# Attention units of one batch and four heads, with the scores finished by VectorE alone

**Profile.** The page is one execution under the profiler, slowest core; times in us unless marked ns, Lnnn a source line. Parts: engine busy times, 40 slices in busy tenths (PEclk is TensorE's granted clock), DMA queues, the critical chain, the costliest instruction groups (busy, mean ns, idle before and its releaser), DMA issues.

```text
span 912.9 us, 15758 instructions
## 1 busy us (share of the span) xinstructions
PE 876.6 (96%) x5228; PEld 772.9 (85%) x5228; DVE 635.1 (70%) x1170; ACT 523.4 (57%) x1214; POOL 477.3 (52%) x313
## 2 busy tenths in 40 slices
PE   6999999899999997999999999999999999997798
PEld 5878888687888887999999999999999999996777
DVE  6887777887666645666666766666667766678684
ACT  6556765657666536655666566566566655655110
POOL 0354444543554416656655676675566567666132
PEclk9999999999999999999999999999999999999899
DMA  8867777578787775645444544544444455441001
GB/s 277 310 248 270 264 262 271 185 276 319 281 300 276 298 277 218 230 164 191 151 145 178 187 164 164 190 174 151 172 173 158 161 190 190 155 165 59 1 23 70
DMA packets 50332, 181.11 MB, mean 198 GB/s; under 512 B 5616, under 2 KB 10352, under 8 KB 41456
## 3 DMA queue, kind: packets, MB, share of 16 engines
q1 hardware_dynamic: 50288, 180.56, 53.9%
HBM read 111.33 MB, written 69.21 MB: 198 GB/s over the span
## 4 chain that ended last, share of the span: by engine, by line
PE 82%; DVE 11%; ACT 3%; issue 2%; POOL 1%; DMA 1%; SPq 0%; DVEq 0%; ACTq 0%; POOLq 0%
PE Vb L1266 7%; PE Vb L1268 7%; PE Vb L1267 7%; PE Sb L1420 5%; PE Sb L1275 4%; PE Sb L1277 4%; PE Sb L1276 4%; PE Ab L1434 4%; PE Ob L1266 3%; PE Ob L1267 3%; PE Ob L1268 3%; PE Kb L1266 3%; PE Kb L1267 3%; PE Kb L1268 3%; PE QP L1408 3%; PE Ab L1275 2%
## 5 line engine op out<-in xcount | busy, mean ns | idle before, releaser
L460 POOL TENSOR_TENSOR bms<-bm,small_s 128x512 f32<-128x512 f32 x64 | 83.7, 1308 | 179.8 <-ACT small_s L651 179.8
L1266 PE MATMUL Vb<-v_hi,c_lo 128*128 128x256 f32 (+1 forms) x528 | 158.9, 301 | 2.1 <-DVE c_lo L825 1.8
L400 POOL TENSOR_TENSOR w_lo<-w_raw,w_hi 128x1280 fp32r<-128x1280 f32 x29 | 86.0, 2965 | 129.6 <-ACT w_hi L529 129.6
L1267 PE MATMUL Vb<-v_lo,c_hi 128*128 128x256 f32 (+1 forms) x528 | 150.1, 284 | 0.0
L1268 PE MATMUL Vb<-v_hi,c_hi 128*128 128x256 f32 (+1 forms) x528 | 150.1, 284 | 0.0
L974 DVE TENSOR_TENSOR s_sb<-Sb,bms 128x512 f32<-128x512 f32 x64 | 44.2, 691 | 105.8 <-POOL bms L460 105.8
L529 ACT ACTIVATE P_hl<-QP 128x512 fp32r<-128x512 f32 x64 | 38.3, 599 | 137.3 <-PE QP L1408 137.3
L665 ACT ACTIVATE p_exp<-s_sb,negmax 128x128 f32<-128x128 f32 x256 | 99.0, 391 | 11.8 <-DVE negmax L976 11.8
L1266 PEld LDWEIGHTS Vb<-v_hi,c_lo 128*128 128x128 f32 x528 | 101.6, 192 | 2.5 <-issue 2.0
L1267 PEld LDWEIGHTS Vb<-v_lo,c_hi 128*128 128x128 f32 x528 | 102.0, 193 | 0.1
L1268 PEld LDWEIGHTS Vb<-v_hi,c_hi 128*128 128x128 f32 x528 | 101.6, 192 | 0.0
(11 more groups left out here) (285 smaller groups left out, 2581.9 us busy)
## 6 DMA issues: line engine op xcount, KB each, us to landing
qk_units<-unit_out SPq DMA_DIRECT2D x128, 512.0 KB, 3.3
qk<-qk_units SPq DMA_DIRECT2D x64, 1024.0 KB, 4.8
w_raw<-wqk SPq DMA_DIRECT2D x31, 512.0 KB, 4.4
v_raw<-wv SPq DMA_DIRECT2D x16, 512.0 KB, 5.6
o_raw<-wo SPq DMA_DIRECT2D x16, 512.0 KB, 5.7
stage<-ctxT SPq DMA_DIRECT2D x8, 256.0 KB, 6.4
acc<-x SPq DMA_DIRECT2D x2, 1024.0 KB, 6.7
bias_sb<-bias SPq DMA_DIRECT2D x32, 64.0 KB, 5.2
```

Of the source, the lines that this page charges most:

```text
L400: pool.tensor_tensor(w_lo[:, n % 2, 0:5, :], w_raw[:, n % 2, 0:5, :], f32(w_hi[:, n % 2, 0:5, :]), ALU.subtract).then_inc(w1_lo, 1)
L460: pool.tensor_tensor(bms[:, :, :], bm[:, :, :], small_s[:, :, :], ALU.add).then_inc(bms_done, 1)
L1266: pe.matmul(dst, w_lo, m_hi, start=start, stop=False)
L1267: pe.matmul(dst, w_hi, m_lo, start=False, stop=False)
```

**Old kernel.**

- Time, median of 3 runs: 916.3 us (916.01 to 919.16)
- The profiled execution's own time: 914.73 us
- Its span: 912.9 us
- TensorE matmul busy: 876.6 us (96%)
- VectorE busy: 635.1 us (70%)
- ScalarE busy: 523.4 us (57%)
- GpSimd busy: 477.3 us (52%)
- Mean granted TensorE clock: 0.991
- DMA over the span: 181.11 MB, 198 GB/s
- Chain that ended last: PE 82%, DVE 11%, ACT 3%, issue 2%

**Computes.**

```python
def _rmsnorm(x, weight):
    return x * jax.lax.rsqrt(jnp.mean(jnp.square(x), axis=-1, keepdims=True) + EPS) * weight

def _L0_xattn_ref(hidden_states, key_value_states, attention_mask, position_bias, ln_weight, w_q, w_k, w_v, w_out):
    x = _rmsnorm(hidden_states, ln_weight)
    h_q = (x @ w_q.T).reshape(b, lq, H, DH)                  # H = 32, DH = 128
    h_k = (key_value_states @ w_k.T).reshape(b, lk, H, DH)
    h_v = (key_value_states @ w_v.T).reshape(b, lk, H, DH)
    score = jnp.einsum('bqhd,bkhd->bhqk', h_q, h_k) + position_bias[None]
    m = attention_mask[:, None]
    score = jax.nn.softmax(jnp.where(m, score, -jnp.inf), axis=-1)
    score = jnp.where(m, score, 0.0)
    attn = jnp.einsum('bhqk,bkhd->bqhd', score, h_v).reshape(b, lq, H * DH)
    return hidden_states + attn @ w_out.T

def _L0_ffn_ref(x, base_W, base_b, router_W, router_b, A, B, expert_map):   # 8 experts of rank 16
    base_out = jnp.einsum('btd,od->bto', x, base_W) + base_b
    probs = jax.nn.softmax(jnp.einsum('btd,nd->btn', x, router_W) + router_b, axis=-1)
    topk_p, topk_i = jax.lax.top_k(probs, E)
    onehot = (expert_map[topk_i][..., None] == jnp.arange(E)).astype(x.dtype)
    w = jnp.einsum('btk,btke->bte', topk_p, onehot)
    h = jnp.einsum('btd,erd->bter', x, A)
    return base_out + jnp.einsum('bter,eor->bto', h * w[..., None], B) * SCALING

x = x + jnp.tanh(g_xattn[0]) * _L0_xattn_ref(_layernorm(x), ctx_4096, mask_BxSxS2_bk0, ...)
x = x + jnp.tanh(g_ffn[0]) * _L0_ffn_ref(_layernorm(x), ...)
```

**Modification.** The 64 units are cut another way: a unit is one batch and four heads, so eight groups of eight units replace sixteen groups of four. The V product of a unit is one tile of 512 columns, the output tile of a batch sums four heads in PSUM, and V and output weights are loaded and split for four heads (the split goes by quarters). `qk_units` has another layout, from which a unit is loaded. VectorE adds bias and mask (which GpSimd still sums) and then both halves of `Sb`; ScalarE's copy `small_s` and GpSimd's sum `bms` are gone. In the last group the gated sum, the statistics and the first tiles of the layer behind attention are spread over the units, and the order of the work behind the last unit is new. Buffers in SBUF are laid out anew, and the PSUM banks of V, output and the last layer are chosen anew.

```diff
+HU = 4
+GROUPS = H // HU
+UNITS = B * GROUPS
+LAST = UNITS - B
...
+            def load_wv(g, q):
+                reached(sp, v_done, B * (g - 1))
+                sp.dma_start(v_raw[q][:, :, :], wv[g, :, :, :]).then_inc(ld_wv, 16)
+            def load_wo(g, q):
+                reached(sp, o_done, B * (g - 1))
+                sp.dma_start(o_raw[q][:, :, :], wo[g, :, :, :]).then_inc(ld_o, 16)
+            def load_bias(g, q):
+                reached(sp, bm_done, B * (g - 1))
+                sp.dma_start(bias4[:, q, :, :], bias[g, :, :, :]).then_inc(ld_bias, 16)
+            def load_unit(g, b):
+                sp.dma_start(f32(qk[:, b % 2, :, :, :]).rearrange("p h a k -> p (h a) k"),
+                             qk_units[2 * g + b // BH, :, :, b % BH, :]).then_inc(ld_qk[b % 2], 16)
...
+                    if not (last and b >= B - 2):
+                        sp.wait_ge(scores_done, B * g + b + 1)
+                        load_unit(g + (b + 2) // B, (b + 2) % B)
+                    if b == 0 and not last:
+                        load_wv(g + 1, 1 - q)
+                    if b == 1 and not last:
+                        load_bias(g + 1, 1 - q)
+                    if b == 3 and not last:
+                        load_wo(g + 1, 1 - q)
+                    if last and b == 0:
+                        for j in range(2):
+                            sp.dma_start(x_again[:, j, :], x[:, j, :]).then_inc(ld_x2[j], 16)
+                        sp.wait_ge(v_done, LAST)
+                        sp.dma_start(loraR_raw, loraR).then_inc(ld_lora, 16)
+                        sp.dma_start(loraB_raw, lora_B).then_inc(ld_loraB, 16)
+                    if last and b >= 2:
+                        sp.wait_ge(f_u, b - 1)
+                        sp.dma_start(x_again[:, b % 2, :], x[:, b, :]).then_inc(ld_x2[b % 2], 16)
+                    if last and b == 3:
+                        sp.wait_ge(o_done, LAST)
                         sp.dma_start(base_raw[:, :, :], baseT).then_inc(ld_base, 16)
-                        sp.dma_start(x_again[:, :, :], x[:, 0:BH, :]).then_inc(ld_x2[0], 16)
-            for g in range(2):
-                group(g)
-            with sp.Fori(2, G - 2) as g:
-                group(g)
-            for g in range(G - 2, G):
-                group(g)
-            sp.wait_ge(f_u, BH)
-            sp.dma_start(x_again[:, :, :], x[:, BH:B, :]).then_inc(ld_x2[1], 16)
+            group(0, 0)
+            with sp.Fori(0, GROUPS // 2 - 1) as pair:
+                for k in range(2):
+                    group(2 * pair + 1 + k, 1 - k)
+            group(GROUPS - 1, 1)
...
+            def bias_and_mask(g, b, q):
+                reached(pool, first_sum_done, B * g + b)
+                if b == 0:
+                    pool.wait_ge(ld_bias, 16 * (g + 1))
+                if isinstance(g, int) and g == 0 and b == 0:
                     pool.wait_ge(mask_done, 1)
-                    pool.wait_ge(m_done[3], J(JOBS - 1))
-                one = bias_sb[:, p, :].rearrange("p (a k) -> p a k", a=1)
-                pool.tensor_tensor(bm[:, :, :], maskneg[:, half * BH:(half + 1) * BH, :],
-                                   one.broadcast_to([P, BH, S]), ALU.add).then_inc(bm_done, 1)
-            def a_remainder(u, half, p):
+                pool.tensor_tensor(bm[:, :, :], bias4[:, q, :, :], maskneg[:, b:b + 1, :].broadcast_to([P, HU, S]),
+                                   ALU.add).then_inc(bm_done, 1)
...
-            def step(g, s, q):
-                t = 4 * g + s
-                first, last = (isinstance(g, int) and g == n for n in (0, G - 1))
-                reached(pool, s_done, t)
-                pool.wait_ge(small_s_done, t + 1)
-                pool.wait_ge(bm_done, t + 1)
-                pool.tensor_tensor(bms[:, :, :], bm[:, :, :], small_s[:, :, :], ALU.add).then_inc(bms_done, 1)
-                if not (first and t < 2):
-                    a_remainder(t - 2, ((s - 2) % 4) // 2, s % 2)
-                if not (last and s == 3):
-                    bias_and_mask(g + (s == 3), (s + 1) % 4)
-                if s == 1 and not last:
-                    split_wv_lo(g + 1, 1 - q)
-                if s == 2:
-                    split_wo_lo(g, q)
-                if last and s < 2:
-                    late_low(s, w_base_lo[:, 2 * s:2 * s + 2, :], base_raw[:, 2 * s:2 * s + 2, :],
-                             w_base_hi[:, 2 * s:2 * s + 2, :])
-                if last and s == 3:
-                    late_low(2, v_lo[LORA_V][:, :, 0:RW], v_raw[:, :, 0:RW], v_hi[LORA_V][:, :, 0:RW])
+                pool.tensor_tensor(lo, raw, f32(hi), ALU.subtract).then_inc(f_w_lo, 1)
+            def late_root(j):
+                h, i = j // BH, j % BH
+                pool.wait_ge(f_stat, j + 1)
+                pool.tensor_tensor(rstd[:, h, i:i + 1], rstd_in[:, h, i:i + 1], half_neg[:, 0:1],
+                                   ALU.pow).then_inc(f_rstd, 1)
+            def step(g, b, q):
+                t = B * g + b
+                first, last = (isinstance(g, int) and g == n for n in (0, GROUPS - 1))
+                if not (first and b < 2):
+                    a_remainder(t - 2, b % 2)
+                if last and b >= BH:
+                    late_root(b - BH)
+                if b < B - 1:
+                    bias_and_mask(g, b + 1, q)
+                elif not last:
+                    bias_and_mask(g + 1, 0, 1 - q)
+                if b == 0 and not first:
+                    split_wo_lo(g, q, 3)
+                if not last and 1 <= b <= 4:
+                    split_wv_lo(g + 1, 1 - q, b - 1)
+                if not last and b >= 5:
+                    split_wo_lo(g + 1, 1 - q, b - 5)
...
-            def small_scores(u):
-                act.wait_ge(scores_done, u + 1)
-                reached(act, bms_done, u)
-                if isinstance(u, int) and u == 0:
-                    act.wait_ge(c12_done, J(JOBS - 1))
-                act.activation(small_s[:, :, :], Sb[:, :, 1, :], ACT.Copy).then_inc(small_s_done, 1)
-            def attention_hi(u, half, p):
+                high(o_hi[q][:, k, :], o_raw[q][:, k, :], wo_hi_done)
+            def attention_hi(u, r):
                 act.wait_ge(pv_done, u + 1)
-                high(by_batch(A_hi[:, half, p, :]), Ab[:, :, 0, :], a_hi_done)
+                reached(act, o_done, u - 1)
...
+            def v_evict_hi(u, b, last):
+                act.wait_ge(v_done, u + 1)
+                reached(act, pv_done, u - 1)
+                high(V_hi[:, b % 2, :, :], heads(v_bank(u, b, last)), v_hi_done)
...
+            def step(g, b, q):
+                t = B * g + b
+                first, last = (isinstance(g, int) and g == n for n in (0, GROUPS - 1))
+                if not (first and b < 2):
+                    attention_hi(t - 2, b % 2)
+                if last and b >= 6:
+                    y_hi(b - 6)
+                if not (first and b < 2):
                     small_attention(t - 2)
-                if not (first and t < 1):
+                if b == 0 and not first:
+                    split_wo_hi(g, q, 3)
+                if not last and 1 <= b <= 4:
+                    split_wv_hi(g + 1, 1 - q, b - 1)
+                if not last and b >= 5:
+                    split_wo_hi(g + 1, 1 - q, b - 5)
+                if last and b == 1:
+                    act.wait_ge(ld_lora, 16)
+                    late_high(loraR_hi, loraR_raw)
+                if last and b == 2:
+                    act.wait_ge(ld_loraB, 16)
+                    late_high(w_loraB_hi, loraB_raw)
+                if last and b >= 4:
+                    act.wait_ge(ld_base, 16)
+                    late_high(w_base_hi[:, b - 4, :], base_raw[:, b - 4, :])
+                if not (first and b < 1):
                     probs_hi(t - 1)
-                if first and s == 0:
-                    v_piece_hi(1, 1)
                 exponentials(t)
-                if not (last and s == 3) and not (first and s == 0):
-                    v_piece_hi(t + 1, (s + 1) % 4)
-                if s == 0 and not last:
-                    split_wv_hi(g + 1, 1 - q)
-                if s == 1:
-                    split_wo_hi(g, q)
-                if last and s == 0:
-                    act.wait_ge(ld_base, 16)
-                if last and s < 2:
-                    late_high(w_base_hi[:, 2 * s:2 * s + 2, :], base_raw[:, 2 * s:2 * s + 2, :])
-                if last and s == 2:
-                    act.wait_ge(ld_lora, 16)
-                    late_high(v_hi[LORA_V][:, :, 0:RW], v_raw[:, :, 0:RW])
+                v_evict_hi(t, b, last)
...
             def scores(u):
                 reached(dve, exp_done, u)
-                dve.wait_ge(bms_done, u + 1)
-                dve.tensor_tensor(s_sb[:, :, :], Sb[:, :, 0, :], bms[:, :, :], ALU.add).then_inc(s_done, 1)
+                dve.wait_ge(scores_done, u + 1)
+                dve.wait_ge(bm_done, u + 1)
```

(302 more changed lines are left out.)

500 lines of the change are left out of this document (183 added, 317 removed).

**Estimate beforehand.** The prediction took TensorE as the bound where the change acts longest, and summed 916.3 - 5 (loop) - 2 (start of attention) - 3 (end) = 906 us, between 895 and 917 us.

**Effect.** The edit saved 1.7% of the run time.

The changed kernel took 902.04 us (median of 4 runs, 901.11 to 903.47) against 917.13 us for the kernel before on the same chip. The ratio is 0.9834, with a 95% interval from 0.981 to 0.9859: 15 us less. The profiled execution has a span of 900.8 us against 912.9 us, so the traces hold 12.1 us of it. The other 3 us are in no trace: the profiled execution of the kernel before took 914.73 us, 2.4 us less than the median, and that of the changed kernel 902.75 us, 0.7 us more.

The account below looks back on a forecast made before the run.

Parts of the forecast that it names:

- 5 us less in the loop: V product on TensorE: 12 matmuls of 512 columns replace 24 of 256, saving 0.08 us a unit, about 5 us in 64.
- 2 us less at the start of attention: TensorE idles 3.3 us of ten, waiting for a chain that loses a copy and slow sum, gains one VectorE pass: 2 us.
- 3 us less in the end: Gated additions spread, one for each unit, but statistics, y and its split added to the same units: 3 us taken off.
- both idle stretches of TensorE in the end: TensorE idle 3.9 and 4.2 us of ten, partly at clock 0.76, behind gated additions in one run, three in 4.77 us.
- the step that the prediction did see: In the end, gated additions that come in one run are spread, one for each unit; the end was given 3 us.
- the score part lies off the path: Where the change acts longest, ScalarE's lost copy and GpSimd's lost sum of 1.30 us are off the path; TensorE is the bound.
- The strongest way to the other side: Last four units: VectorE gets some 4 us more each, paces TensorE by 2 us a unit; 922 us; chance of slower 0.12.

**Why the prediction was right, and where its sum was not.**

The prediction said 906 us, from three terms: 5 us less in the loop, 2 us less at the start of attention and 3 us less in the end. The kernel took 902.0 us against 917.1, ratio 0.9834. The direction and the range held, one term was right, one had the wrong sign and one was too small by a factor of three. That the sum still came within 4 us is luck: in the traces the term for the start is 7.4 us off to the one side and the term for the end 7.1 us off to the other.

**The main cause is the end.** The prediction gave it 3 us, for gated additions spread over the units. From the moment when TensorE transposes the probabilities of unit 59 (of units 0 to 63) to the last instruction the trace has 91.0 us where it had 101.1, 10.1 us less and with 1.5 us of matmuls more in it. The step that failed was to put both idle stretches of TensorE in the end, 3.9 and 4.2 us of ten, to one run of VectorE, and not to ask when a batch is finished. Behind 850 us the kernel before waits for something else: 2.4 us for the normalised input of the next layer and 2.6 us for its low part, and neither wait is left in the changed kernel. With units of four batches and one head, four batches wait for the second unit of the last group and four for the last unit; with units of one batch and four heads, each unit ends one batch. The gated sum of the first batch starts at 805.8 us instead of 844.9 us, so its statistics, transposes and splits run while TensorE still has attention matmuls. The changed kernel with that layer's work for batches 0 to 3 put behind the last unit took 909.9 us (ratio 0.9943), its last stretch 98.5 us instead of 91.0: the early start of the layer is worth 7.5 us of the 10.1, shown. That it is the shape of the units which lets it start early, and not only the new order of the work, is read from the code and was not tried. The kernel before with the first four of its eight gated additions spread, one for each unit, took 913.6 us against 917.0 (ratio 0.997), its last stretch 3.0 us shorter: the step that the prediction did see was sized well for these four, it just was not the main one. The two parts can overlap, and each was measured in another kernel, so their sum is no proof that nothing else counts.

**The clock follows the same waits.** In the kernel before TensorE idles 5.8 us between 830 and 850 us at granted clock 0.91, and then works at 0.83 up to 870 us, between the two levels of 1.2 and 2.4 GHz. In the changed kernel it idles 1.2 us there and has 1.00 in both windows. Part of the gain in the end is thus matmuls that run at the full clock, with less idle time ahead of them; how much of it was not measured apart. The clock may also hold part of the 3 us that no trace has: of 25 executions of the kernel before, those of 917 us and more have a mean granted clock of 0.981 to 0.987, those under 915 us 0.987 to 0.991.

**The loop was right, in place and in size.** The prediction said that TensorE is the bound, that the score part lies off the path, and that V matmuls of 512 columns save 0.08 us for a unit, 5 us in all. Units went from 7.913 to 7.803 us, 6.0 us less over 55 of them. V has 0.08 us of the 0.11 us (1.47 + 1.44 us for its two halves against 1.51 + 1.48 us); the rest lies in the output tiles between them (1.37 us each against 1.39). The changed kernel with V in matmuls of 256 columns again has 7.91 us for most units, with the output tiles back at 1.39 us too, and took 914.7 us (ratio 0.9978), so all of this term is the form of the V matmul and none the score path. The kernel before with ScalarE's copy and GpSimd's sum replaced by two VectorE additions keeps its 7.913 us and took 913.6 us (ratio 0.9958): finishing the scores on VectorE alone is worth 3.4 us by the medians, and none of it in the loop.

**The kernel with V in 256 columns showed a cost that the prediction had no word for.** It lost 12.7 us against the changed kernel, twice what the spacing of the matmuls gives. With 56 matmuls for each of 16 units in the loop's body, TensorE waited 1.93 and 1.68 us where the body begins anew, for nothing else in the trace, and the queue that brings instructions moved 0.79 MB in 48 packets, where the changed kernel has 0.41 MB in 25. The Trainium skill says in "Runtime: NRT & Kernel Launch", section "Instruction fetch mechanics", that a taken branch to a target outside the window of prefetched instructions stalls the engine until they are fetched. The place of the two waits and the packets agree with it; why 16 units of 44 matmuls show no such wait was not tried.

**The start went the other way.** The prediction took 2 us off, since the chain of the scores loses a copy and a slow sum. From the first unit to the fifth (the transposes of units 0 and 4) the start took 37.8 us instead of 32.4, 5.4 us more. The step that failed is that the prediction put the larger loads at nothing. The V weights of a group now come in one load of 1 MB that lands in 10.0 us (median), where 512 KB landed in 5.6 us, and it is issued one unit ahead of the split that needs it. ScalarE stood 9.46 us in that split, the copy of the probabilities behind it, and TensorE waited 8.14 us and then ran at clock 0.66 in the window from 350 us on. The Trainium skill says in "PSUM — Partial Sum Buffer", section "Engine vs sequencer instructions", that the queues of ScalarE, VectorE and GpSimd are strictly first in, first out; the row of ScalarE's copy right behind its wait agrees. With these splits two units later in the first group, and those of the base weights one unit later in the last group, the kernel took 893.4 us: 6.5 us less at the start and 2.5 us less in the end. Its start is 31.3 us, 1.1 us less than in the kernel before, whose own start varies by some 0.6 us (31.9 us in the one with four gated additions spread): without the wait the term has the sign that the prediction gave it. In the steady groups ScalarE waits up to 3.4 us for the same load, and the units stay 7.8 us apart.

**The strongest way to the other side half came true.** The prediction feared that VectorE would pace the last four units by 2 us each. Four of them are 8.7 to 12.1 us long where the steady ones have 7.8; 2.4 us of the longest was the wait for the base weights, as it is 9.7 us long with their splits a unit later. That work then is missing behind the last unit: from the transposes of unit 59 to those of unit 62 it takes 31.4 us against 27.1, from there to the end 59.6 us against 74.0, so the balance is a gain.

**What to carry to other kernels.**

When units are cut another way, ask first when each result that the next stage needs is complete: one batch finished with every unit lets the next layer run under matmuls, and that was worth more (7.5 us) than everything saved within the units (6.0 us). Ask second which in-order list waits for each load that the new cut has made larger; a split that waits for 1 MB ahead of a copy on the path cost 6.5 us, and moving it two units later gave them back. Check each term of a forecast against its own stretch, since two errors of 7 us can hide in a sum that comes out right. An engine with spare time gains nothing from a shorter list in a loop that TensorE fills to 100%, but matmuls of 512 columns in place of twice as many of 256 did.

**What the runs showed of the hardware.**

- Four in-place gated additions of 128x512 from SBUF took 6.92 us in one run, and 4.00 us when spread. Standing in a run is not what makes them slow, as four others in a run took 3.77 us. During the slow run GpSimd was at work on its own SBUF sums, one of which took 1.74 us instead of 1.30 us at that time. That the two engines slow each other was not isolated.
- A loop on TensorE whose body has 16 units of 56 matmuls lost 1.7 to 1.9 us each time that the body began anew, and moved twice the instruction bytes; with 8 units of 56 or 16 of 44 the traces have no such wait.
- The layout of `qk_units` doubled the number of DMA packets (50332 to 102399 for the same 181 MB), and the load of a unit of 1 MB landed in 6.3 us instead of 4.8 us. In a loop with 7.8 us for a unit this cost no time that the trace shows.
